# Another interleaving of two streams' steps in a four-layer attention kernel

### Which function is being tuned?

```python
# layer 0: self attention, cross attention, MLP; 16 heads of 16, mask multiplied in
x = x + attention(layernorm(x), layernorm(x), mask) @ w_ao      # "sa"
x = x + attention(layernorm(x), ctx, mask) @ w_co               # "ca"
x = x + gelu(layernorm(x) @ w1) @ w2
# layer 1: attention over 512 keys (ctx and x), 16 heads of 16; rmsnorm, MLP     # "la"
# layer 2: grouped attention, 32 query heads and 8 key heads of 8; layernorm     # "ga"
# layer 3: token shift, linear recurrence over the 256 tokens, channel mix
def step(s, rkvw):
    r_t, k_t, v_t, w_t = rkvw
    a = k_t[..., :, None] * v_t[..., None, :]
    out = jnp.einsum('bhi,bhij->bhj', r_t, u * a + s)
    s = a + w_t[..., :, None] * s
    return (s, out)
_, out = jax.lax.scan(step, s0, rkvw)
x1 = x + groupnorm(out) * g @ Wo.T
x  = x1 + sigmoid(xr2 @ Wfr.T) * (square(relu(xk2 @ Wfk.T)) @ Wfv.T)
```

### What does the change do?

The table of run lengths has other values. The step list of a stream, every instruction, every tile and the number of steps of each stream stay; the numbers of the semaphores' waits and the turns in the shared PSUM banks are computed from the order and follow it.

```diff
@@ -91,25 +91,24 @@
 
 
 TURNS = (
-    5, 1, 8, 1, 12, 1, 4, 1, 11, 1, 14, 1, 3, 1, 3, 2, 5, 1, 2, 4, 1, 4, 1, 1, 1, 5, 1, 2, 1, 7, 1, 13, 1, 1, 1, 1,
-    1, 7, 1, 2, 1, 2, 1, 2, 2, 1, 1, 1, 1, 1, 1, 1, 5, 1, 3, 1, 12, 1, 1, 1, 10, 2, 7, 1, 4, 1, 1, 1, 6, 2, 2, 3, 2,
-    4, 2, 6, 1, 5, 2, 1, 2, 4, 1, 2, 1, 8, 3, 4, 1, 12, 1, 1, 1, 11, 2, 1, 3, 1, 2, 1, 2, 2, 1, 1, 1, 1, 1, 1, 4, 1,
-    2, 1, 1, 3, 10, 1, 4, 1, 4, 2, 1, 1, 1, 1, 2, 4, 2, 1, 2, 1, 2, 1, 2, 1, 4, 1, 2, 1, 1, 1, 3, 1, 1, 2, 4, 1, 2,
-    1, 1, 1, 3, 1, 1, 2, 5, 1, 2, 1, 4, 3, 3, 1, 1, 3, 1, 1, 3, 1, 1, 1, 2, 2, 1, 20, 1, 1, 1, 1, 1, 1, 1, 3, 1, 1,
-    1, 3, 2, 1, 2, 1, 1, 5, 1, 1, 1, 1, 1, 2, 1, 3, 2, 3, 2, 1, 2, 1, 3, 2, 2, 1, 1, 2, 1, 1, 7, 1, 8, 1, 10, 1, 4,
-    2, 2, 1, 4, 1, 1, 1, 1, 2, 1, 1, 3, 1, 8, 1, 1, 1, 1, 1, 2, 1, 3, 1, 3, 2, 2, 2, 1, 1, 4, 1, 1, 1, 1, 3, 2, 2, 1,
-    1, 1, 1, 5, 1, 1, 1, 2, 2, 1, 1, 2, 2, 3, 3, 2, 1, 1, 3, 1, 1, 2, 1, 2, 2, 1, 7, 1, 2, 1, 3, 1, 3, 1, 4, 1, 5, 1,
-    1, 1, 2, 1, 4, 2, 7, 1, 4, 1, 1, 1, 2, 2, 1, 1, 3, 1, 6, 2, 14, 1, 7, 1, 3, 1, 1, 1, 1, 2, 1, 1, 3, 2, 3, 2, 4,
-    2, 1, 1, 2, 2, 2, 4, 1, 6, 1, 1, 1, 2, 1, 5, 1, 4, 1, 1, 1, 6, 1, 7, 1, 3, 1, 1, 1, 15, 1, 1, 1, 5, 1, 1, 3, 1,
-    1, 1, 3, 1, 2, 1, 15, 1, 2, 1, 1, 1, 6, 1, 8, 2, 1, 2, 8, 1, 3, 1, 2, 1, 3, 3, 1, 1, 1, 1, 1, 4, 1, 4, 1, 1, 2,
-    1, 1, 13, 1, 12, 1, 1, 1, 1, 1, 5, 1, 4, 1, 2, 1, 1, 1, 3, 1, 2, 3, 1, 3, 1, 2, 5, 8, 3, 1, 2, 10, 1, 23, 2, 2,
-    2, 1, 2, 1, 2, 7, 2, 1, 3, 2, 3, 3, 1, 2, 3, 3, 2, 1, 12, 1, 1, 1, 1, 1, 2, 1, 1, 1, 5, 1, 5, 2, 1, 1, 3, 2, 2,
-    1, 6, 1, 1, 1, 1, 2, 6, 2, 2, 1, 1, 2, 2, 2, 2, 1, 1, 1, 1, 1, 2, 1, 3, 1, 1, 4, 3, 1, 1, 1, 3, 2, 1, 2, 2, 2, 1,
-    3, 1, 7, 1, 16, 4, 2, 1, 4, 2, 4, 1, 5, 1, 1, 1, 1, 1, 1, 1, 1, 1, 1, 1, 1, 3, 3, 1, 1, 2, 1, 1, 1, 2, 2, 1, 1,
-    10, 2, 2, 1, 8, 1, 3, 1, 1, 1, 7, 1, 1, 1, 4, 1, 2, 1, 4, 1, 1, 1, 2, 1, 6, 1, 2, 3, 2, 2, 3, 2, 1, 1, 1, 1, 2,
-    1, 3, 1, 3, 2, 3, 2, 5, 1, 1, 1, 6, 2, 3, 2, 1, 1, 2, 2, 2, 1, 1, 5, 2, 1, 1, 2, 1, 3, 1, 10, 1, 6, 3, 1, 1, 3,
-    1, 6, 3, 4, 1, 3, 1, 3, 1, 4, 3, 2, 2, 9, 1, 2, 1, 1, 1, 19, 1, 3, 1, 1, 2, 8, 1, 7, 1, 2, 2, 2, 1, 2, 1, 2, 1,
-    2, 2, 3)
+    2, 1, 8, 1, 5, 1, 21, 1, 16, 1, 6, 1, 3, 1, 4, 1, 1, 2, 1, 1, 1, 8, 1, 3, 1, 6, 1, 9, 1, 3, 1, 4, 1, 1, 1, 1, 1,
+    3, 1, 7, 1, 1, 1, 2, 1, 1, 1, 2, 1, 1, 1, 1, 2, 1, 4, 1, 5, 1, 8, 2, 4, 1, 1, 1, 9, 2, 8, 1, 4, 1, 2, 2, 5, 1, 1,
+    2, 3, 3, 1, 8, 2, 2, 1, 2, 1, 4, 1, 5, 1, 6, 1, 3, 1, 1, 2, 10, 2, 15, 2, 1, 4, 2, 3, 2, 3, 1, 2, 1, 2, 1, 2, 3,
+    1, 2, 18, 1, 1, 1, 1, 2, 3, 2, 2, 3, 2, 1, 8, 1, 6, 2, 1, 2, 5, 1, 4, 2, 4, 1, 1, 1, 1, 2, 1, 1, 2, 1, 3, 3, 5,
+    3, 2, 1, 1, 1, 1, 3, 1, 2, 2, 2, 1, 6, 1, 13, 1, 3, 1, 1, 2, 9, 1, 2, 1, 1, 1, 2, 1, 1, 2, 2, 1, 4, 3, 3, 3, 2,
+    4, 1, 1, 2, 3, 1, 1, 1, 7, 1, 8, 1, 12, 1, 7, 2, 5, 1, 1, 1, 1, 1, 1, 1, 1, 1, 3, 2, 1, 2, 2, 1, 1, 1, 3, 1, 3,
+    2, 4, 1, 1, 1, 3, 1, 2, 2, 3, 1, 1, 3, 1, 2, 4, 1, 3, 1, 1, 1, 2, 3, 6, 1, 1, 3, 3, 3, 1, 2, 2, 4, 1, 3, 1, 9, 1,
+    1, 1, 5, 2, 6, 1, 1, 1, 1, 1, 3, 1, 1, 1, 1, 1, 3, 1, 5, 1, 2, 1, 1, 1, 4, 1, 1, 1, 7, 1, 1, 1, 1, 1, 14, 1, 4,
+    1, 3, 2, 2, 1, 2, 1, 2, 1, 3, 1, 1, 1, 3, 1, 2, 2, 1, 1, 2, 2, 1, 1, 1, 4, 2, 1, 1, 3, 1, 6, 1, 4, 1, 6, 1, 3, 1,
+    9, 1, 1, 1, 4, 1, 11, 1, 8, 2, 1, 1, 1, 3, 1, 3, 1, 3, 1, 6, 2, 5, 2, 9, 1, 10, 1, 1, 1, 1, 1, 8, 1, 4, 1, 1, 1,
+    1, 1, 1, 1, 1, 6, 1, 2, 1, 4, 1, 2, 1, 5, 1, 1, 1, 2, 1, 1, 2, 3, 2, 6, 1, 8, 1, 3, 2, 1, 1, 4, 1, 4, 1, 1, 1, 1,
+    3, 1, 1, 4, 1, 4, 1, 1, 3, 1, 4, 1, 1, 1, 1, 1, 5, 1, 6, 1, 17, 1, 10, 1, 2, 2, 2, 1, 2, 4, 1, 3, 1, 1, 2, 2, 3,
+    3, 1, 2, 5, 17, 1, 2, 1, 1, 3, 2, 2, 3, 1, 1, 1, 1, 1, 8, 1, 1, 1, 1, 2, 3, 1, 3, 1, 4, 1, 3, 1, 4, 1, 1, 1, 2,
+    1, 1, 1, 3, 1, 2, 2, 2, 1, 1, 1, 1, 2, 1, 1, 1, 3, 2, 1, 1, 3, 1, 2, 1, 2, 1, 5, 2, 20, 2, 2, 1, 2, 1, 6, 1, 4,
+    1, 2, 1, 1, 2, 3, 1, 2, 3, 1, 4, 1, 1, 2, 2, 1, 2, 1, 1, 1, 9, 1, 6, 3, 3, 1, 1, 1, 1, 1, 2, 1, 2, 3, 6, 2, 2, 1,
+    6, 1, 3, 1, 1, 2, 2, 1, 7, 1, 8, 2, 2, 2, 4, 2, 1, 1, 6, 1, 2, 1, 4, 1, 2, 1, 2, 2, 4, 1, 2, 1, 2, 2, 1, 1, 1, 2,
+    1, 1, 1, 1, 1, 2, 2, 4, 1, 5, 1, 9, 2, 5, 2, 6, 1, 4, 1, 3, 1, 3, 1, 2, 1, 1, 1, 3, 1, 4, 2, 5, 3, 5, 2, 3, 1,
+    15, 1, 5, 1, 1, 1, 1, 1, 8, 1, 6, 1, 2, 2, 3, 1, 1, 1, 3, 1, 1, 2, 3)
 
 
 def tile_heads(a, i):
```

### What did one profiled run look like?

One profiled execution on the slowest core, in us unless ns is written; L12 is line 12 of the kernel. 1 busy time (PEld: TensorE's weight loads), 2 busy tenths in 40 slices (PEclk: granted clock), 3 DMA queues, 4 the chain that ended last, 5 costly groups with the idle time before them and its releaser, 6 DMA issues.

```text
span 1215.1 us, 15937 instructions
## 1 busy us (share of the span) xinstructions
PE 936.1 (77%) x5728; PEld 637.7 (52%) x5728; DVE 701.9 (58%) x2192; ACT 577.7 (48%) x1165; POOL 88.6 (7%) x112
## 2 busy tenths in 40 slices
PE   3989897877786869576788988877878757686765
PEld 2656575545454436464556666654464533354554
DVE  2779746555163744766676863646533447447575
ACT  1768654134533876231465764620626229771203
POOL 4000101100011000000020001011000100000000
PEclk9799989879988879888798998887788878997988
DMA  8001405321123000001040110315011210000000
GB/s 276 1 1 44 117 1 130 125 42 32 40 66 107 5 2 1 1 1 35 1 140 1 44 37 12 83 70 144 1 32 40 66 40 2 2 1 0 1 1 17
DMA packets 32765, 53.42 MB, mean 44 GB/s; under 512 B 4856, under 2 KB 25464, under 8 KB 31200
## 3 DMA queue, kind: packets, MB, share of 16 engines
q1 hardware_dynamic: 26176, 28.65, 9.8%
q0 software_dynamic: 5936, 21.63, 5.3%
q10 hardware_dynamic: 576, 2.13, 0.4%
HBM read 44.26 MB, written 7.95 MB: 43 GB/s over the span
## 4 chain that ended last, share of the span: by engine, by line
PE 52%; DVE 26%; ACT 11%; DMA 5%; issue 4%; POOL 1%; SPq 1%; POOLq 0%; DVEq 0%; ACTq 0%
PE psL L690 13%; PE psL L697 6%; PE psO L820 5%; PE psL L869 5%; PE psA L768 4%; DVE psA L1379 4%; ACT pt L1116 3%; PE psB L781 3%; DVE stk L1543 3%; PE psB L799 3%; PE psA L753 3%; PE psL L718 2%; DVE psA L1361 2%; PE psL L984 2%; DMA stk<-scr_q 2%
## 5 line engine op out<-in xcount | busy, mean ns | idle before, releaser
L1379 DVE CUSTOM_DVE_ANT_0 psA<-psA,pm 128x256 f32<-128x256 f32 (+1 forms) x384 | 185.8, 544 | 107.0 <-PE psA L753 106.3
L799 PE MATMUL psB<-stk 98*128 98x256 bf16 x512 | 104.4, 302 | 55.0 <-ACT psB L1099 28.7
L1088 ACT ACTIVATE pq<-pq,rmax 128x256 f32<-128x256 f32 x256 | 115.7, 502 | 43.6 <-DVE rmax L1369 42.7
L690 PE MATMUL psL<-actT,place 128*128 128x256 f32 x448 | 121.5, 429 | 14.1 <-DMA place<-in_W_w_co 5.5
L1116 ACT ACTIVATE pt<-psB 128x512 f32<-128x512 f32 x192 | 110.4, 592 | 45.6 <-PE psB L799 45.0
L753 PE MATMUL psA<-stk 96*128 96x256 bf16 x512 | 101.0, 307 | 37.3 <-DVE rmax L1379 27.1
L820 PE MATMUL psO<-pt,pm 128*32 128x256 f32 x1536 | 113.6, 417 | 10.9 <-ACT oh L1126 4.4
L690 PEld LDWEIGHTS psL<-actT,place 128*128 128x128 f32 x448 | 95.2, 219 | 35.5 <-issue 11.1
L799 PEld LDWEIGHTS psB<-stk 98*128 98x128 bf16 x512 | 41.2, 104 | 113.0 <-ACT psB L1099 56.1
L768 PE MATMUL psA<-stk 16*128 16x256 f32 (+1 forms) x512 | 83.2, 447 | 11.5 <-DVE rmax L1369 11.3
L781 PE MATMUL psB<-ident,pq 128*128 128x128 f32 x512 | 86.2, 302 | 5.4 <-ACT pt L1113 5.3
(11 more groups left out here) (167 smaller groups left out, 1490.9 us busy)
## 6 DMA issues: line engine op xcount, KB each, us to landing
place<-in_W_w POOLq DMA_DIRECT2D x4, 1024.0 KB, 6.7
place<-in_W_m POOLq DMA_DIRECT2D x4, 1024.0 KB, 6.5
scr_q<-stk SPq DMA_DIRECT2D x8, 384.0 KB, 2.7
stk<-scr_q SPq DMA_DIRECT2D x8, 384.0 KB
stk<-scr_q SPq DMA_DIRECT2D x8, 256.0 KB
place<-in_W_w_qkv POOLq DMA_DIRECT2D x2, 768.0 KB, 6.5
scr_kc<-stk SPq DMA_DIRECT2D x4, 384.0 KB, 2.7
stk<-scr_kc SPq DMA_DIRECT2D x4, 384.0 KB
```

The source lines that it names most:

```text
L690: mm = pe.matmul(t, w[:, kc, col:col + m], rhs[:, kc, :], start=(kc == 0), stop=(kc == n - 1))
L799: mm = pe.matmul(t[:, j * S:j * S + S], ks[c // 2][0:FOLD_AT + 2, hh // per, c % 2 * P:c % 2 * P + P], qs[0:FOLD_AT + 2, hh, :], start=(j ...
L1088: ins = act.activation(p[:, j * S:j * S + S], p[:, j * S:j * S + S], ACT.Exp, bias=z.rmax[:, col:col + 1], scale=-1.0)
L1379: ins = dve.tensor_tensor_reduce(t, t, madd, 1.0, NEG, ALU.add, ALU.max, z.rmax[:, qc * 32 + h0 + j:qc * 32 + h0 + j + 1])
```

### How long did it take before?

| | us |
|---|---|
| runs | 1220.68, 1222.39, 1234.35 |
| median | 1222.39 |
| the profiled execution's own time | 1216.93 |
| its span | 1215.1 |
| TensorE (PE) busy | 936.1 (77%) |
| TensorE weight loads (PEld) busy | 637.7 (52%) |
| VectorE (DVE) busy | 701.9 (58%) |
| ScalarE (ACT) busy | 577.7 (48%) |
| GpSimd (POOL) busy | 88.6 (7%) |

### What did the forecast say?

The prediction took TensorE to bound the kernel loosely. From 1222 us it subtracted a net gain of 4 us, left from 25 us of waits moved in both directions, giving 1218 us, with a range of 1192 to 1248 us.

### Did it help?

The kernel now needs 1.5% less time.

The kernel with the new table takes 1205.88 us (median of 4 runs, 1203.39 to 1209.5) against 1223.36 us before (4 runs): a ratio of 0.9849, with a 95% interval of 0.9809 to 0.9889. That is 17.5 us or 1.5% faster. The profiled execution took 1207.67 us with a span of 1205.8 us; the one of before, 1216.93 us, lies 6 us under its kernel's median, so the two spans differ by only 9.3 us.

The account below looks back on a forecast made before the run.

Parts of the forecast that it names:

- TensorE bounds the kernel loosely: Whole kernel: TensorE busy 936.07 us of a 1215.1 us span, about 279 us idle, with 52% of the chain of waits.
- The coarse stagger: Step distance between the two streams, said to hardly move: from the start, 54 against 6 steps before, 52 against 5 after.
- The reshuffle: New order at equal stagger: moves a quarter of 98.9 us of TensorE waits, 25 us in both directions, netting 4 us gain.
- three waits: TensorE's waits before transposes of a normalised tile (43.1 us), before scores (27.1 us) and before masked scores (28.7 us), together 98.9 us.
- The two passes leave similar gaps: Passes over the batches: 31.5 us idle in 0 to 150 us, 22.0 us in 600 to 750 us; a gap can be had twice.
- The granted clock is scatter without a sign: TensorE's clock, 0.83 to 0.94 over the stretches, was said to add scatter in neither direction.
- The way to the slower side: VectorE gets both streams' score reductions at once, psA stays full, two stretches lose 12 us each: 1246 us; slower by over 1%: 0.27.

### Why was the prediction right in its range and missed the size?

The main cause of the 1.5% is that the new table, in the second pass over the batches alone, puts ready matmuls of one stream ahead of matmuls of the other whose inputs ScalarE or VectorE has not finished. TensorE's idle time in that pass falls from 146.5 us (147.7 us in a second trace) to 131.1 us, half of it in waits for ScalarE (43.9 to 36.0 us) and half in waits for VectorE (81.7 to 74.6 us). With the new order in the second pass alone the kernel took 1201.6 us, with it in the first pass alone 1221.8 us, against 1223.0 us before. Whether a higher granted clock adds to this is open: TensorE was busy 482.6 and 487.7 us in the new second pass and 486.7 to 493.0 us in the old one, which overlap.

- *TensorE bounds the kernel loosely, with 279 us idle.* Right. The gain was found in that idle time: 279.0 to 263.3 us between the first two traces, with equal instruction counts. The Trainium skill, "TensorE: Matmul & The Clock Gate", Part 2, says that matmuls stay in program order and only weight loads are pulled ahead. The trace agrees: while a matmul of stream 0 waited 1.27 us for ScalarE's copy, the next transposed tile of stream 1 was ready and still ran behind it, 3.56 us after that wait had ended. With a transposed tile and a score tile put ahead of the waiting matmul, the wait was gone.
- *The coarse stagger stays, so the change can only reshuffle waits within stages.* Right. At the point where stream 0 has done 404 steps stream 1 has done 390 in both orders, and the gain of a stretch could be moved into the old table alone: one stretch of 46 and 68 steps brought 8 to 9 us by itself.
- *The reshuffle moves 25 us in both directions, and nets 4 us of gain.* This is the step that failed. It was applied to three waits, those for the normalised tile, for free score banks and for the mask that ScalarE writes. In the second pass these three alone fell by 9.8 us, from 49.8 to 40.0 us, of which the wait for the mask made 5.8 us (16.9 to 11.1 us); in the first pass they rose by 1.5 us. The other waits, which the sum left out, gave the rest of the 15.4 us. It is short waits that went: counted in the timelines of the second pass, waits of 0.3 to 1.5 us sum to 71.0 us (97 of them) before and 60.4 us (86) after, those over 3 us to 38.0 and 39.2 us. A net of 4 us was a guess between two larger numbers and not read from any row.
- *The two passes leave similar gaps, so a gain can be had twice.* Wrong. All of the gain is in the second pass. The windows of 150 us that were compared (31.5 and 22.0 us idle) do not hold the same steps. Cut at equal steps, the first pass had the same idle time with either order (132.6 and 132.1 us). There the reshuffle did net nothing: waits for ScalarE rose by 4.9 us and waits for VectorE fell by 5.9 us. Why it came out even there and not in the second pass was not tested.
- *The granted clock is scatter without a sign.* Not refuted for the kernel's time, wrong for a single stretch. There the same matmuls took 91.4, 88.6, 89.0 and 91.1 us in four traces with the old order of it and 83.8, 84.0, 84.0 and 83.2 us in four with the new one. But the kernel with this stretch alone took 1213.9 us against 1222.1 us, and its 5 to 6 us less of idle time explain that within the interval. For a whole pass the scatter is large: two traces of the same kernel differ by 7.0 us of busy time in the first pass. The two traces with the new order in that pass (452.2 and 454.9 us) lie at the top of the six with the old order (443.8 to 452.3 us), and the timed runs show no cost of it.
- *The way to the slower side, VectorE taking both streams' score reductions at once.* It did not come. VectorE's share of the stretch from 600 to 750 us rose from 102.55 to 110.74 us, but that stretch does not hold the same steps in both kernels; over the second pass VectorE is busy 368.2 and 370.1 us. TensorE's wait for score banks to be freed fell from 27.1 to 20.3 us over the kernel, most of it in the first pass (13.2 to 7.4 us), where no time was gained.

The measured time is 12 us below the forecast of 1218 us. The range held, but it is 56 us wide, and the outcome that came, faster by over 1%, had been given 0.36, a little less than the 0.37 for a change within 1%. So the mechanism was right and its size was not; that the number falls into the range owes more to the width than to the sum.

### What carries over to other kernels?

In this kernel, whose streams share engines with a fixed program order, the order alone was worth 1.5%, and the gain was found in waits of about 1 us between a matmul and the instruction that feeds it, where a ready tile of the other stream was put between the two. It is a second place to look behind the few long waits, which stayed. Compare two orders at points where both have done the same steps, and by the idle time of the bounding engine, since its busy time carries the clock's scatter. Splicing the two orders at such points tells in a few runs where a gain lies, and shows that parts of it can be taken alone, though the parts need not add.

### What did the runs show of the hardware?

The granted clock can fall to half behind waits that are all short, and then costs more than they do. In the kernel before TensorE waited 1.36 us for the score maxima at 772.6 us; its longest wait in the 36 us ahead of that one was 1.27 us, and the clock had stood at full speed for 30 us (1.00 from 744 to 774 us). From 774 us on it was granted half speed, although it was then busy without a gap. The stretches before and after that wait (from:to us, us, busy us and instructions of TensorE, its weight loads, VectorE, ScalarE and GpSimd, granted clock, DMA share, GB/s), in the kernel before:

```profile
760.00:774.00 14.00, 11.36 (x78) 8.53 (x78) 11.54 (x36) 8.67 (x21) 0.00 (x0) 1.00 0.39 96
774.00:785.00 11.00, 11.00 (x64) 6.82 (x68) 6.90 (x25) 7.41 (x17) 0.00 (x0) 0.53 0.55 95
```

With the new order in this stretch of the second pass alone, where the wait at the same score tile is 0.75 us:

```profile
757.00:771.00 14.00, 13.25 (x94) 9.88 (x93) 12.46 (x40) 10.60 (x25) 0.48 (x1) 1.00 0.26 74
771.00:781.00 10.00, 9.65 (x84) 6.55 (x82) 8.43 (x32) 8.92 (x22) 0.00 (x0) 1.00 0.91 149
```

At 1.2 GHz (0.53 is nearly all of a stretch at half speed) 64 matmuls take 11.0 us, at 2.4 GHz 84 take 9.65 us. A score group of 8 matmuls takes 2.08 us in the one and 1.14 us in the other; the timeline of TensorE in the kernel before:

```profile
779.55 2.08 PE L768 MATMUL psA<-stk 16*128 16x256 f32 x8
```

And with the new stretch:

```profile
774.29 1.14 PE L768 MATMUL psA<-stk 16*128 16x256 f32 x8 [0.21 <-DVE rmax L1369]
```

The Trainium skill, "TensorE: Matmul & The Clock Gate", Part 1, says that the gate is set by how busy TensorE has lately been and that activity releases it. The rows go with that in direction: before the fall the engine was busy for 11.36 of 14 us, and in the run where it did not fall 13.25 of 14 us. They do not show that this wait is the cause. Of the four traces with the old order here, all with the same wait of 1.36 us at this tile, three show a fall within 1 us behind it (0.53 from 774 to 785 us, 0.50 from 784 to 787 us and 0.50 from 781 to 790 us), and the one with the new first pass shows none. The four with the new order, where that wait is 0.75 us, show none there. So a fall is not certain for a given wait; over four traces each, the busy time of the whole stretch of 101 to 113 us separated the two orders without overlap.
